# Loading and projecting batch 0 before the third weight block, in a layer-norm and sign-weight product kernel

**Profile.** The page is one execution under the profiler, slowest core; times in us unless marked ns, Lnnn a source line. Parts: engine busy times, 40 slices in busy tenths (PEclk is TensorE's granted clock), DMA queues, the critical chain, the costliest instruction groups (busy, mean ns, idle before and its releaser), DMA issues.

```text
span 1198.8 us, 21279 instructions
## 1 busy us (share of the span) xinstructions
PE 1179.8 (98%) x6240; PEld 1011.7 (84%) x6241; DVE 970.8 (81%) x1051; ACT 901.7 (75%) x1802; POOL 186.2 (16%) x137
## 2 busy tenths in 40 slices
PE   5999999999999999999999999999999999999998
PEld 4888888888888888888888888888888888888886
DVE  7888888878888878878878888887887888888786
ACT  6677877777777777777777777777777777777773
POOL 0011111111111111111111111111111111111111
PEclk8999999999999999999999999999999999999999
DMA  7143343343343333334334334333333433433342
GB/s 281 47 131 106 114 132 105 116 130 105 105 137 109 105 123 123 105 120 126 105 105 139 107 105 131 115 106 121 125 105 110 129 113 105 134 112 105 118 128 70
DMA packets 133884, 141.22 MB, mean 118 GB/s; under 512 B 98545, under 2 KB 99570, under 8 KB 133874
## 3 DMA queue, kind: packets, MB, share of 16 engines
q1 hardware_dynamic: 131792, 141.09, 37.6%
q10 hardware_dynamic: 2082, 0.01, 0.1%
HBM read 73.67 MB, written 67.37 MB: 118 GB/s over the span
## 4 chain that ended last, share of the span: by engine, by line
issue 95%; PE 1%; DVE 1%; DMA 1%; POOL 1%; POOLq 1%; ACT 0%; SPq 0%; DVEq 0%
POOL rstd L558 1%; PE big_ps L317 1%; DMA w_rows<-in_L_ffn_weight 1%; DVE signT L433 0%; PE h_ps L296 0%; POOLq L563 0%; POOLq L555 0%; ACT w_sign L261 0%; DMA sq_own<-sq_dram 0%; DVE scaled L531 0%; DMA sq_dram<-sq_group 0%; DVE ys L535 0%; DVE h L393 0%; SPq L177 0%; DVE lo L409 0%
## 5 line engine op out<-in xcount | busy, mean ns | idle before, releaser
L317 PE MATMUL big_ps<-signT,hi 128*128 128x512 f32 x2064 | 650.4, 396 | 4.6 <-DVE signT L433 2.5
L317 PE MATMUL big_ps<-signT,lo 128*128 128x512 f32 x2064 | 639.1, 390 | 0.0
L317 PEld LDWEIGHTS big_ps<-signT,lo 128*128 128x128 f32 x2064 | 387.7, 188 | 82.6
L317 PEld LDWEIGHTS big_ps<-signT,hi 128*128 128x128 f32 x2064 | 378.6, 188 | 78.2 <-issue 3.0
L247 ACT ACTIVATE hw<-h,lnw_t 128x128 f32<-128x128 f32 x1024 | 313.9, 389 | 75.9 <-DVE h L393 75.3
L558 POOL TENSOR_TENSOR rstd<-var_eps,neg_half 128x1 f32<-128x1 f32 x128 | 185.1, 1446 | 972.7 <-DVE var_eps L428 964.4
L224 ACT ACTIVATE x_copy<-xs 128x1024 f32<-128x1024 f32 x128 | 135.4, 1058 | 187.3 <-DMA xs<-in_x 187.3
L296 PEld LDWEIGHTS h_ps<-subj_w,xc 128*128 128x128 f32 x2048 | 250.0, 193 | 9.9
L296 PE MATMUL h_ps<-subj_w,xc 128*128 x2048 | 250.7, 276 | 0.0
L409 DVE TENSOR_TENSOR lo<-hw,hi 128x1024 fp32r<-128x1024 f32 x129 | 157.8, 1224 | 30.6 <-ACT hi L239 28.9
L373 DVE SCALAR_TENSOR_TENSOR scaled<-big_ps,rstd,out_gain 128x1024 f32<-128x1024 f32 x127 | 162.2, 1277 | 12.3 <-issue 10.6
(11 more groups left out here) (26 smaller groups left out, 51.5 us busy)
## 6 DMA issues: line engine op xcount, KB each, us to landing
xs<-in_x SPq DMA_DIRECT2D x128, 512.0 KB, 3.9
out<-ys SPq DMA_DIRECT2D x127, 512.0 KB, 2.9
sq_own<-sq_dram SPq DMA_DIRECT2D x512, 0.5 KB, 2.0
w_rows<-in_L_ffn_weight SPq DMA_DIRECT2D x8, 512.0 KB, 8.1
sq_dram<-sq_group SPq DMA_DIRECT2D x128, 2.0 KB, 1.4
subj_w<-in_L_cond_weights SPq DMA_DIRECT2D x1, 512.0 KB, 12.8
bias_dev<-in_fside_8xS SPq DMA_DIRECT2D x1, 512.0 KB, 13.6
out_gain<-in_L_ffn_gamma SPq DMA_DIRECT2D x1, 512.0 KB, 8.7
```

Of the source, the lines that this page charges most:

```text
L317: return nc.tensor.matmul(big_ps[:, par, o:o + HALF], part[:, par, k * P:(k + 1) * P], signT[:, k, o:o + HALF], start=(k == 0 and part is hi),
```

**Timings so far.**

| What | Value |
|---|---|
| Time, median of 3 (lowest, highest) | 1199.6 us (1199.55, 1200.51) |
| Profiled execution: its time, its span | 1200.54 us, 1198.8 us |
| TensorE matmul busy | 1179.8 us, 98% of the span |
| VectorE, ScalarE busy | 970.8 us (81%), 901.7 us (75%) |
| Idle before the large products' matmuls, whole span | 4.6 us |
| Centring of batch 0 on ScalarE (four instructions) | 16.71 to 19.28 us |
| The two bias instructions on VectorE | 19.78 to 21.72 us |
| Issue to landing: batch 0's subject weights; bias | 12.8 us; 13.6 us |

**Computes.**

```python
w = weights[subjects]; b = bias[subjects]                  # 8 subjects, 128x128 each
h = jnp.einsum('bct,bcd->bdt', x, w) + b[:, :, None]       # "project"; x is 128 x 128 x 1024, f32
mean = jnp.mean(h, axis=-1, keepdims=True)
var = jnp.mean(jnp.square(h - mean), axis=-1, keepdims=True)
xn = (h - mean) * jax.lax.rsqrt(var + EPS) * ln_weight + ln_bias
quant_w = jnp.sign(weight)                                 # 1024 x 1024
scale = jnp.max(jnp.abs(weight))
out = jnp.einsum('bsk,ok->bso', xn, quant_w) * scale * gamma + beta
return x + out
```

**Change tried.** The loads of batch 0, the subject weights and the bias are issued after weight block 1 instead of after block 7. ScalarE centres batch 0 after the sign of block 1. TensorE projects batch 0 after turning block 1; batch 1 is projected after step 3 of the large product of batch -1, and not again in the first window. VectorE prepares the bias and takes h of batch 0 before it keeps blocks 2 to 7, and the block maxima, which only the output's scale needs, are taken in another order.

```diff
-            for j in range(K):
+            def load_weights(j):
                 sp.dma_start(w_rows[:, j, :], weight[j * P:(j + 1) * P, :]).then_inc(w_loaded[j], 16)
+
+            load_weights(0)
+            load_weights(1)
             load(0, 0)
             sp.dma_start(subj_w[:], cond_w.rearrange("s c d -> c s d")).then_inc(subj_w_loaded, 16)
             sp.dma_start(bias_dev[:], ...)
+            for j in range(2, K):
+                load_weights(j)
             load(1, 1)
...
             for j in range(K):          # ScalarE
                 act.wait_ge(w_loaded[j], 16)
                 nc.scalar.activation(w_sign[:, j, :], w_rows[:, j, :], ACT.Sign).then_inc(signed, 1)
+                if j == 1:
+                    centre(0, 0, 1, False)
                 if j == 2:
                     act.wait_ge(hw_done, 1)
                     high_part(-1, 1, False)
-            centre(0, 0, 1, False)
-            centre(1, 1, 1, False)
             act.wait_ge(lnw_loaded, 16)
             scale_and_square(0, 0, False, first=True)
+            centre(1, 1, 1, False)
...
-                    if k == 0 and with_projection_of_0:      # in large_product
-                        project(0, 0, first=True)
+                    if k == 3 and with_projection_of_1:
+                        project(1, 1)
...
                 last.then_inc(turned, 1)                     # turns on TensorE
+                if j == 1:
+                    pe.wait_ge(subj_id_loaded, 16)
+                    pe.wait_ge(subj_w_loaded, 16)
+                    project(0, 0, first=True)
             pe.wait_ge(kept, K)
-            pe.wait_ge(subj_id_loaded, 16)
-            pe.wait_ge(subj_w_loaded, 16)
-            large_product(-1, 1, False, with_projection_of_0=True)
+            large_product(-1, 1, False, with_projection_of_1=True)
 
             def window(i, u, steady):
-                project(i + 1, (u + 1) % 2)
+                if steady or i >= 1:
+                    project(i + 1, (u + 1) % 2)
                 large_product(i, u % 2, steady or i >= 1)
...
             block_max(0)                                     # VectorE
+            keep(0)
             block_max(1)
-            for j in range(K):
-                keep(j)
-                if j == 3:
-                    low_part(-1, 1, False)
-
-
+            keep(1)
             dve.wait_ge(bias_loaded, 16)
             ...
             dve.wait_ge(subj_id_loaded, 16)
-            block_max(2)
-            block_max(3)
             take_h(0, 0, False)
-            for j in range(4, 7):
+            for j in range(2, K):
+                keep(j)
+                if j == 3:
+                    low_part(-1, 1, False)
+            for j in range(2, 5):
                 block_max(j)
             low_part(0, 0, False)
             sum_partitions(0, first=True)
+            block_max(5)
+            take_h(1, 1, False)
+            block_max(6)
             block_max(7)
-            take_h(1, 1, False)
             dve.wait_ge(w_max_step, K)
```

More of the change, by code:

```diff
@@ L299, in project, with large_product @@
                 last.then_inc(projected, 1)
-            def large_product(b, par, steady, with_projection_of_0=False):
+            def large_product(b, par, steady, with_projection_of_1=False):
                 pe.wait_ge(hi_done, b + 2)
```

**Estimate beforehand.** TensorE was taken to set the pace from batch 0's large product on: 4.9 us later start less 1.75 us gained is about 3.1 us, taken as 2.8 us for a shorter slow stretch: 1202.4 us, range 1200.5 to 1204.2.

**Effect.** About level: a run takes 0.24% more time than it did.

The changed kernel takes 1202.43 us (median of 8 runs, 1201.0 to 1204.57) beside 1199.57 us of the kernel before (8 runs, 1198.44 to 1200.51): ratio 1.0024, 95% interval 1.0013 to 1.0035, so about 2.9 us slower. In a second comparison it was 1202.2 beside 1200.17 us, ratio 1.0017 (1.0008 to 1.0026), 2.0 us slower: beyond the 0.2% of the forecast by the first comparison, within them by the second. The profiled executions lie closer together, 1201.3 us with a span of 1199.5 us after, 1200.54 us with 1198.8 us before; the first is 1.1 us under its median, the second 1.0 us over its own.

What follows compares the result with a forecast made beforehand.

Steps and rivals of the forecast that it cites:

- the 0.2% of the forecast: Whole kernel: the band counted as unchanged; chances were faster 0.08, within 0.2% 0.34, slower 0.58.
- The later start: Before the first large product: TensorE starts it near 24.4 instead of 19.50 us, 4.9 us later.
- Who ends last: Before the first large product: VectorE's queue, keeps ending near 24.3 us, ends last; loads would allow about 22.5 us.
- The projection taken out: Between last kept block and batch 0's large product: one projection fewer, about 1.75 us gained; slow start again costs about 2.7.
- TensorE sets the pace from batch 0 on, so the time moves by as much as the start of that product.: From batch 0's large product on: 9.07 us per window, TensorE hardly idle, so its start, 33.00 us before, moves the time.
- the sum of 3.1 us: Start of batch 0's large product: 4.9 us later start less 1.75 us gained, about 3.1 us later.
- the 2.8 us that were entered: Total time: the slowdown finally taken instead of about 3.1 us, allowing for a shorter slow stretch.
- The way to the other side: First large product: TensorE enters at fast clock, giving back 2.7 us; with keeps 2 us earlier, 1198.0 us; faster: chance 0.08.

**Why the prediction was right, and where it was not.**

The kernel became 2.9 us slower (1202.43 against 1199.57 us; 2.0 us in a second comparison). The main cause: the loads of batch 0, the subject weights and the bias now stand ahead of six weight blocks, the copies of those blocks come later, and TensorE's first large product, which needs all of them, starts at 25.41 instead of 19.50 us. With the loads alone reordered it already started at 24.45 us, and the time rose by 5.1 us (1204.74 against 1199.61 us). At batch 1 the delay of the whole change is 3.6 us, and the kernel before could hide a part of it, because it waited for something else.

- **The later start.** Forecast was a start 4.9 us later; measured are 5.9 us (5.5 us in a second trace). The 1.0 us is the projection among the turns: expected from 11.2 us, it ran from 12.27 us, and h was taken from 16.21 instead of 14.9 us. Batch 0 was centred by 10.96 us, as expected; what held the projection after that the profile does not name. Likely it is the subject weights, which the prediction left out of this sum: their load was issued at 2.1 us and took 9.1 us to land.
- **Who ends last.** The prediction held VectorE's queue of copies responsible, and rightly: they end right before the product. It put the queue's late start down to h of batch 0, taken first, and thought that the loads alone would allow a start at about 22.5 us. With the loads alone reordered it was 24.45 us, and with the copies put ahead of h of batch 0 in the changed kernel 24.47 us. So 5.0 us belong to the loads and the copies queued behind them, 0.5 to 0.9 us to VectorE's new order. The split was wrong, not the sign.
- **The projection taken out.** Forecast was a gain of 1.75 us and a slow stretch of the clock that costs as much as before. From the first large product to batch 0's there were 13.50 us before (33.00 - 19.50) and 11.28 us after (36.69 - 25.41), 2.2 us less. The clock did fall to 1.2 GHz again, as foreseen.
- **"TensorE sets the pace from batch 0 on, so the time moves by as much as the start of that product."** This is the step that failed. That start moved by 3.7 us (36.69 against 33.00 us) and batch 1's by 3.6 us (45.64 against 42.07 us), more than the sum of 3.1 us and the 2.8 us that were entered; from batch 3 on the two traces are only 1.85 us apart. In the kernel before TensorE waited 1.47 us ahead of batch 2's product and 0.31 us ahead of batch 3's; after the change no wait stands there that the brackets show, and about 0.2 us ahead of batch 2 by the starts. The table of the kernel before already had a sign of it: 4.6 us of idle time ahead of the large products' matmuls, of which the 2.47 us ahead of the first are only a part. So a delay forecast about 0.8 us too small and a wait left out, worth 1.7 us in the traces, pull in opposite directions; that the median then lay on the forecast of 1202.4 us is in part luck. The 1.85 us are near the 2.0 us of the second comparison; where the 0.8 us more of the first come from is not shown.
- **What it waited for.** GpSimd's all-reduce of the weight maximum needs the last block maximum, and the next that GpSimd computes, batch 0's reciprocal deviation, starts 8.3 us later, though the variance lay ready for 3.4 us. VectorE waits 1.61 us for it and comes late to batch 2's low part. That was shown by moving it: with the all-reduce done early, on two blocks' maxima, the kernel before took 1197.61 instead of 1199.71 us, with next to no TensorE or VectorE work taken away ahead of batch 2; with only VectorE's order changed so that the maximum comes first, 1196.76 instead of 1200.17 us. With the early all-reduce in both, the change costs 3.6 us (1201.22 against 1197.61 us), about the full delay of TensorE.
- **The way to the other side.** Keeping TensorE at the fast clock was to give back 2.7 us. With unused matmuls ahead of the first large product the clock stayed fast, but in the kernel before it gave nothing (1200.01 against 1199.71 us): of 2.5 us gained at batch 1's projection 0.95 us were left at batch 2's product after a wait of 2.16 us, and a slow stretch of the clock behind that wait took the rest. In the changed kernel 0.71 us were waited and 1.85 of 2.6 us were left at batch 2's product; the medians differ by 1.05 us (1201.15 against 1202.2 us), within the intervals.

Open: how the time spreads over single runs (1201.0 to 1204.57 us after the change) was not traced run by run, and TensorE's mean granted clock does not order them (0.996 at both ends). In the one pair of profiles the spans differ by 0.7 us only, so 1.1 us of the 1.85 us come back between the last products and the last stores; what gives them back is not shown.

**What to carry to other kernels.**

Before a start-up delay is added to the time, look for the first wait of the bottleneck engine behind it: waits of 1.8 us in the rows of TensorE hid 1.7 us of a 3.6 us delay in the traces, and took most of what an earlier start would have brought. A load that is moved up delays everything that it overtakes, and here the overtaken blocks were what the first large product needs; the loads alone cost 5.1 us, and the rest of the change, the earlier projection with it, earned back 2 to 3 us of them. Where an engine has one odd instruction early on, such as the all-reduce here, put what it needs first in the other queues: two moved steps on VectorE were worth about 3 us.

**What the runs showed of the hardware.**

- On GpSimd, the first reciprocal deviation started 8.3 us after the all-reduce and the memset behind it in the kernel before (8.34 us in the changed one, 8.76 us with the loads alone reordered, 7.27 us with the maximum first), with nothing in the profile that it waited for. With the all-reduce 24 us earlier it followed the variance at once. The Trainium skill ("GPSIMD Engine Reference", section 2.1, "Instruction dispatch") says that the first call to a freshly loaded kernel pays a load of code of about 6 us that no instruction in the profile shows. The gap here is like that in that nothing in the profile shows it, but it is longer, 8.3 us; no run here shows whether code is loaded in it, or what else may lie in it.
- A wait in the middle can cost clock too. With the unused matmuls in the kernel before, TensorE waited 2.16 us ahead of batch 2, and the granted clock of the stretch from 50 to 60 us was 0.83 on average, so part of it ran at 1.2 GHz. With the loads alone reordered it was 0.83 from 55 to 65 us, around and behind a wait of 2.00 us. With the matmuls it took 10.68 us from batch 2's product to batch 3's. In the kernel before, with a wait of 1.47 us, the stretch from 45 to 60 us had 1.00, and the same way took 9.63 us.
- The row of the granted clock is not always to be trusted at the start. In the kernel before with the early maximum it reads 1.00 from 19 to 25 us, but there the first pair of matmuls took 1.22 us, the next 1.05 us and the projection 3.30 us, as at the slow clock in the kernel before (1.22, 1.05 and 3.62 us). The durations of the matmuls are the safer sign.
